# A k-nearest-neighbour graph convolution on one core: another engine writes the adjacency, and tiles are released one step sooner

## The chip, the cores and the metric

The kernel runs on one core of one Trainium2 chip. The metric is the device time of an execution in microseconds (us), the median of several runs. A core has five engines, each with a queue of its own that it works through in order: TensorE (PE in the profile; PEld is its weight load), VectorE (DVE), ScalarE (ACT), GpSimd (POOL) and SyncE (SP), which here only starts DMAs. They meet at semaphores: an instruction waits until a semaphore has reached a value, and raises another when it is done.

## What is computed

The input is four images of 128 channels and 32 x 32 points. After a group normalisation (32 groups of 4 channels) each image is a graph of N = 1024 nodes:

```python
emb  = x_flat @ dist_w.T                      # 32 numbers a node
d2   = sq[:, :, None] + sq[:, None, :] - 2 * emb @ emb.T
idx  = top_k(-sqrt(clip(d2, 0)), 24)          # 24 nearest nodes of each node
adj  = (one of the 24) & (dist <= 10) | eye   # N x N, zeros and ones
X    = x_flat @ fc_w.T + fc_b
Dv, De = row sums, column sums of adj
out  = ((adj / De) @ adj.T / Dv) @ X + x_flat # then batch norm over all images, Silu
return x + out
```

## The kernel before

An image is cut into 8 tiles of 128 nodes; the 32 tiles of the four images are numbered k = 0 to 31, and k is also the step in which VectorE finds the threshold of tile k. A tile goes through the engines so:

- **Keys.** `fill_key` (TensorE, L381) multiplies the tile's operands with all 1024 nodes of its image, in two halves of 512; a key is minus half the squared distance. `drain_key` (ScalarE, L587) copies the halves to SBUF. Keys are made four steps ahead.
- **Threshold.** `limit` (VectorE) takes the 8 largest of each of 16 chunks (L809), then in three rounds (L824, L829) the 24th largest of these, and writes `thr` (L835). The chunks of the next tile are worked between the rounds.
- **Adjacency.** `mark` (ScalarE, L595) compares key with threshold by Sign, 128 x 1024, with the row sum in `cs`. `adjacency` (GpSimd) clips the row sum to `low` (L708), for the flag, and turns sign into zeros and ones, H (L713).
- **Flag.** `flag` (TensorE, L388) adds `low` over the 128 rows with a matmul in float32, which the profile shows as two passes. `read_flag` (VectorE, L849) copies the sum, and `release` (L855 to L860) branches: where a row holds more than 24, `pick` rebuilds the tile by a slow path; else the tile is released, by raising `h_ready` and `key_used`.
- **Scatter.** `scatter` (TensorE, L406) multiplies the tile's H with three bfloat16 pieces of X, 24 matmuls of 128 x 128, and adds to `pt` over the 8 tiles of the image. A DMA on SP's queue writes the transposed tile into HT.
- **Image boundary.** When all 8 tiles are scattered, `scale_t` (VectorE, L894 to L900) divides `pt` by the column sums. `t_high`, `t_residual`, `t_middle`, `t_low` (ScalarE and GpSimd) cut the result into three pieces. `pt` is free for the next image behind `scale_t`.
- **Gather.** `gather` (TensorE, L435) multiplies these pieces with HT: 48 matmuls of 512 columns for an image, spread over the steps of the next images by the table `GATHER`. `out_part` (VectorE, L929) and `residual` (GpSimd, L699) follow.

Between these stand the parts of the coming images: `embed` (L344) and `norms` (L355) on TensorE, with `squares`, `copy_left` and `copy_right` on ScalarE; `normalise` on GpSimd; `fill_x` (L368) with `drain_x`, `x_middle`, `x_low`. Each engine's order is written out by hand, step by step. In step k TensorE runs `fill_key` of tile k + 4, the scatter of the tiles released in VectorE's step k - 1, `embed`, `norms` or `fill_x` where due, the flag of tile k - 1, and the step's gather matmuls. ScalarE begins step k with `mark` of tile k - 1.

`LAG` = 3 says that VectorE releases tile k - 3 in step k; in the last image it releases tile k - 2. `SCALE_STEP` says in which step of an image `scale_t` of the image before stands: 3, 3 and, in the last image, 2. The gather of image b - 1 begins two steps behind it (one in the last image), with 10, 10, 10 matmuls in one image and 6, 6, 6 or 9, 9 in the next.

At the end: batch-norm statistics (`bn_aggr`, L995), a root (ScalarE, L651), a reciprocal and the affine numbers (VectorE), Silu over all four images (ScalarE, L654), the last addition (VectorE) and nine stores. The roots of the group normalisation (L529) are ScalarE's too.

Of the kernel before, what the change touches and what calls it, by code (L numbers as in the profile page):

```python
# [28 lines left out]
SIGNS = 3  # L29
# [3 lines left out]
LAG = 3  # L33
AHEAD = 4

SCALE_STEP = {1: LAG, 2: LAG, 3: LAG - 1}

# [18 lines left out]
FULL = N - 2 * NEAREST  # L56
UNDER = P * FULL - 0.5
UNDER_BITS = int(np.float32(UNDER).view(np.int32))

KEY_SCALE = float(np.nextafter(np.float32(1), np.float32(0)))  # L60
# [3 lines left out]
LOWEST = -3.0e38  # L64

HIGHEST = -1.0e-20
# [26 lines left out]
def build(nc, x, fc_wT, fc_b, dist_wide, gamma, beta, const, norm_rows, inv_rows, out):  # L93
    ctx = ExitStack()
    with ctx:
# [6 lines left out]
        def sem(name):  # L102
# [16 lines left out]
        gn_sd = sb("gn_sd", [P, B])  # L119
        gn_rs = sb("gn_rs", [P, B])  # L120
        eps_col = sb("eps_col", [P, 1])
        warm = sb("warm", [P, 1])
# [18 lines left out]
        low = sb("low", [P, THRS])  # L141
        least = sb("least", [P, 1])
        work = sb("work", [P, N])
        sign = sb("sign", [P, SIGNS, N], BF16)
# [3 lines left out]
        picked = sb("picked", [P, 1])  # L148
# [17 lines left out]
        names = ("const_in d_in w_in x_in0 x_in1 x_in23 out_done setup ones_cols gstat gmean gdm gvar gsd gscale "  # L166
                 "xn0_ready xn_ready filled drained po_filled po_drained e_sq n_filled l_made r_made norm_out norm_in "
                 "x_hi x_res x_mid "
                 "x_lo limited signed lowered flagged flag_read clipped noise_made key_used h_ready h_used t_scaled t_hi t_res "
# [141 lines left out]
        def _(pe):  # L311
# [72 lines left out]
            def flag(k):  # L384
                pe.wait_ge(s["lowered"], k + 1)
                if k >= FLAGS:
                    pe.wait_ge(s["flag_read"], k - FLAGS + 1)
                pe.matmul(flag_at(k), low[:, k % THRS:k % THRS + 1], cst[:, C_ONE:C_ONE + 1], start=True,  # L388
                          stop=True).then_inc(s["flagged"], 1)

            def scatter(k):
                b, t = divmod(k, TILES)
                if t == 0:
                    pe.wait_ge(s["x_lo"], 2 * (b + 1))
                    if b == 0:
# [13 lines left out]
                mm.then_inc(s["h_used"], 1)  # L409
# [107 lines left out]
        def _(act):  # L517
# [7 lines left out]
            act.activation(warm[:, :], eps_col[:, :], ACT.Sqrt)  # L525

            def group_sd(k, a, z):
                act.wait_ge(s["gvar"], k + 1)
                act.activation(gn_sd[:, a:z], g_sums[k][:, B:B + z - a], ACT.Sqrt, bias=eps_col[:, :]).then_inc(s["gsd"], 1)  # L529
# [59 lines left out]
            def mark(k):  # L589
# [25 lines left out]
            group_sd(0, 0, 1)  # L615
# [3 lines left out]
            group_sd(1, 1, 2)  # L619
# [5 lines left out]
            for b in range(B):  # L625
                for t in range(TILES):
# [3 lines left out]
                    if k == 2:  # L630
                        group_sd(2, 2, B)
# [18 lines left out]
            act.wait_ge(s["stats_done"], 1)  # L650
            act.activation(bn_s[:, 0:1], bn_mv[:, 1:2], ACT.Sqrt, bias=eps_col[:, :]).then_inc(s["bn_sd"], 1)  # L651
# [6 lines left out]
        def _(pool):  # L658
            pool.memset(filler[:, :], 1.0).then_inc(s["filler_set"], 1)  # L659
            pool.memset(eps_col[:, :], GN_EPS).then_inc(s["setup"], 1)  # L660

# [40 lines left out]
            def adjacency(k):  # L702

                b, t = divmod(k, TILES)
                pool.wait_ge(s["signed"], k + 1)
# [22 lines left out]
            self_noise(0)  # L728
            pool.wait_ge(s["gscale"], 2)
# [6 lines left out]
            for b in range(B):  # L736
                for t in range(TILES):
                    k = b * TILES + t
                    if k > 0:
                        adjacency(k - 1)  # L740
# [4 lines left out]
                    if k == 4:  # L745
                        pool.wait_ge(s["gscale"], 3)
# [14 lines left out]
            adjacency(ALL - 1)  # L761
            for h in range(2):
                residual(B - 2, h)

        @block.vector
        def _(dve):
# [31 lines left out]
            def group_inverse(k, a, z):  # L798
                dve.wait_ge(s["gsd"], k + 1)
                dve.reciprocal(gn_rs[:, a:z], gn_sd[:, a:z]).then_inc(s["gscale"], 1)  # L800
# [12 lines left out]
            def limit(k):  # L813
# [9 lines left out]
                for r in range(3):  # L823
# [3 lines left out]
                    if r < 2:  # L827
                        dst = cwork[:, r, :]
                        replaced = signal(dve.match_replace(dst, top[:, r, :], src, 2 * FIRST_OUT))  # L829
# [32 lines left out]
            def pick(k):  # L862
# [19 lines left out]
                then(dve.tensor_reduce(picked[:, :], H[:, k % HS, :], AX.X, ALU.add))  # L882
                then(dve.tensor_scalar(cs[:, b, t:t + 1], picked[:, :], -2.0, float(N), ALU.mult, ALU.add))
# [58 lines left out]
            group_inverse(0, 0, 1)  # L942
# [17 lines left out]
            for b in range(B):  # L960
                for t in range(TILES):
# [4 lines left out]
                    if k == 3:  # L966
                        group_inverse(2, 2, B)
# [30 lines left out]
            dve.wait_ge(s["stats_done"], 1)  # L998
# [5 lines left out]
            link(dve.reciprocal(bn_s[:, 1:2], bn_s[:, 0:1]))  # L1004
# [33 lines left out]
```

## Time and profile before

| | |
|---|---|
| median of 3 runs | 198.05 us (194.03 to 201.93) |
| the profiled execution's own time | 196.93 us |
| its span in the profile | 194.9 us |
| mean granted clock of TensorE | 0.954 |

The span runs from the first instruction of the profile to the last. The rows below are of this one execution. In a timeline row stand the start in us from the span's start, the duration in us, the engine, the line, the operation, out<-in with the number of columns, and, in brackets, how long the engine was idle before and which event ended that. Rows of equal instructions that follow one another are merged (x24). A wait for several semaphores is put down to the one that came last; "remote" is written where no instruction of the profile accounts for the moment.

### The profile page before, as it was taken

Reading aid. Unit: us, or ns where it says so; the run is one execution under the profiler, and the core shown is the slowest. Engines: PE = TensorE matmul, PEld = TensorE weight load, DVE = VectorE, ACT = ScalarE, POOL = GpSimd, SP = SyncE. Lnnn points to the kernel's source line nnn. Section 1 sums busy time; section 2 is a strip of 40 time slices with the busy share of each in tenths; the row PEclk is TensorE's granted clock in tenths of the full one; section 3 lists DMA queues with packets and bytes.
Section 4 is the critical chain, followed back from the end, with each engine's and each line's share of the span. In section 5 each row is a group of like instructions: output and inputs, shape, how many; then the busy total and the mean of one; then the engine's idle time right before and its main releaser. Section 6 shows DMA issues by size and latency. Waiting matters only on the chain.

```text
span 194.9 us, 4418 instructions
## 1 busy us (share of the span) xinstructions
PE 168.0 (86%) x1353; PEld 98.6 (51%) x1365; DVE 153.6 (79%) x910; ACT 109.3 (56%) x191; POOL 90.3 (46%) x128
## 2 busy tenths in 40 slices
PE   7888997989799968799999899999989999999300
PEld 2323522565357536455557555557547557947200
DVE  1666999999999209899988599978879987598663
ACT  2046769996767919964453796444458332070291
POOL 1003436489752881872222399985209953600000
PEclk9999999999969996999999999999999999999855
DMA  5801000463256403244343535353363935500038
GB/s 176 316 8 1 2 3 1 60 98 67 55 82 86 56 0 111 56 71 93 57 56 54 57 111 96 71 108 57 56 54 40 174 60 113 108 0 3 0 138 294
DMA packets 44411, 14.85 MB, mean 76 GB/s; under 512 B 41816, under 2 KB 42456, under 8 KB 44384
## 3 DMA queue, kind: packets, MB, share of 16 engines
q1 hardware_dynamic: 43520, 14.14, 37.4%
q10 hardware_dynamic: 864, 0.40, 0.8%
q8 instruction: 11, 0.18, 0.4%
q14 instruction: 16, 0.13, 0.3%
HBM read 4.02 MB, written 2.13 MB: 32 GB/s over the span
## 4 chain that ended last, share of the span: by engine, by line
PE 73%; ACT 14%; DVE 5%; issue 3%; another core or an unknown queue 2%; POOL 1%; ACTq 1%; DVEq 0%; POOLq 0%
PE pt L406 22%; PE pg L381 17%; PE po L435 15%; PE pt L435 5%; PE po L344 3%; ACT key L587 3%; PE pt L456 3%; PE po L368 3%; ACT left L537 3%; ACT sign L595 3%; DVE xn L1010 2%; PE misc L388 1%; PE po L355 1%; ACT right L543 1%
## 5 line engine op out<-in xcount | busy, mean ns | idle before, releaser
L809 DVE MAX8 cand<-key 128x8 f32<-128x64 f32 x512 | 81.0, 210 | 0.7
L406 PEld LDWEIGHTS pt<-xp,H 128*128 128x128 bf16 x768 | 46.3, 100 | 17.9 <-issue 14.7
L587 ACT ACTIVATE key<-pg 128x512 f32<-128x512 f32 x64 | 34.7, 592 | 36.8 <-PE pg L381 32.1
L406 PE MATMUL pt<-xp,H 128*128 128x128 bf16 (+1 forms) x768 | 51.2, 224 | 0.0
L381 PE MATMUL pg<-right,left 64*128 64x512 f32 x128 | 42.0, 656 | 7.2 <-ACT key L587 6.4
L595 ACT ACTIVATE sign<-key,thr 128x1024 bf16<-128x1024 f32 x32 | 36.7, 1146 | 10.1 <-DVE thr L835 9.6
L713 POOL TENSOR_SCALAR H<-sign 128x1024 bf16<-128x1024 bf16 x32 | 33.5, 1046 | 2.5
L435 PE MATMUL po<-HT,tp 128*128 128x512 bf16 x134 | 31.6, 379 | 1.4 <-issue 1.3
L708 POOL TENSOR_SCALAR low<-cs 128x1 f32<-128x1 f32 x32 | 6.0, 188 | 55.2 <-ACT sign L595 54.5
L381 PEld LDWEIGHTS pg<-right,left 64*128 64x128 f32 x128 | 12.7, 186 | 17.2 <-issue 7.7
L435 PEld LDWEIGHTS po<-HT,tp 128*128 128x128 bf16 x144 | 12.9, 98 | 13.7
L824 DVE MAX8 top<-cwork 128x8 f32<-128x128 f32 x64 | 17.7, 276 | 0.1
L824 DVE MAX8 top<-cand 128x8 f32<-128x128 f32 x32 | 9.2, 288 | 5.4 <-DVE cand L809 3.7
L456 PE MATMUL pt<-filler 128*128 128x512 bf16 x32 | 10.7, 474 | 1.4 <-POOL filler L659 1.3
L435 PE MATMUL pt<-HT,tp 128*128 128x256 bf16 (+1 forms) x71 | 10.4, 307 | 0.5 <-ACT tp L603 0.5
L675 POOL TENSOR_TENSOR xr<-x,xp 128x512 f32<-128x512 f32 x8 | 9.1, 1132 | 2.8 <-ACT xp L577 2.8
L894 DVE TENSOR_SCALAR rde<-pt 128x6 f32<-128x6 f32 (+1 forms) x8 | 0.9, 157 | 10.9 <-remote 8.2
L682 POOL TENSOR_TENSOR xp<-xr,xp 128x512 bf16<-128x512 f32 x8 | 9.0, 1127 | 0.1
L388 PEld LDWEIGHTS misc<-cst,low 128*1 128x1 f32 x64 | 2.7, 81 | 12.5 <-issue 6.3
L344 PE MATMUL po<-xn,dW 128*64 128x512 f32 x32 | 7.7, 603 | 1.5 <-DVE xn L945 0.8
L435 PEld LDWEIGHTS pt<-HT,tp 128*128 128x128 bf16 x72 | 7.0, 98 | 3.8 <-issue 0.4
L829 DVE MATCH_REPLACE8 cwork<-top,cand 128x128 f32<-128x128 f32 x32 | 8.8, 276 | 0.0
(87 smaller groups left out, 187.3 us busy)
## 6 DMA issues: line engine op xcount, KB each, us to landing
out<-xn SPq DMA_DIRECT2D x7, 256.0 KB, 2.2
dvb<-inv_rows SPq DMA_DIRECT2D x3, 512.0 KB, 4.6
x_sb<-x SPq DMA_DIRECT2D x1, 1024.0 KB, 6.0
x_sb<-x SPq DMA_DIRECT2D x1, 512.0 KB, 3.4
HT<-H SPq DMA_TRANSPOSE x32, 3.2
x_sb<-x ACTq DMA_DIRECT2D x1, 256.0 KB, 3.3
x_sb<-x SPq DMA_DIRECT2D x1, 256.0 KB, 3.5
out<-xn SPq DMA_DIRECT2D x2, 128.0 KB, 2.5
```

The costliest lines, as they stand in the source:

```text
L344: mm = pe.matmul(po[rows, h, :], dW[:, rows], xn[:, b, half * HALF:(half + 1) * HALF], start=True, stop=False, skip_group_check=True)
L381: pe.matmul(pg[:, h, :], left[rows, b % 2, at:at + P], right[rows, b % 2, :], start=True, stop=True).then_inc(s["filled"], 1)
L406: mm = pe.matmul(pt[:, j // T_BLOCKS, at:at + wide], lhs, x_cols(b, t, q, wide), start=(t == 0 and j % T_BLOCKS == 0 and q == 0), stop=(t ...
L435: mm = pe.matmul(out_bank(b, part), tp[:, b % 2, q, j * C:(j + 1) * C], HT[:, b % 2, j, a:z], start=(j == 0 and q == 0), stop=(j == TILES ...
L456: pe.matmul(pt[:, 1, :], filler[:, 0:P], filler[:, :], start=True, stop=True, skip_group_check=True)
L587: act.activation(key[:, k % KEYS, cols], pg[:, h, :], ACT.Copy).then_inc(s["drained"], 1)
L595: act.activation(sign[:, k % SIGNS, :], key[:, k % KEYS, :], ACT.Sign, scale=-KEY_SCALE, bias=thr[:, k % THRS:k % THRS + 1], accum_out=cs[ ...
L675: pool.tensor_tensor(x_tiles(xr32, h), x_tiles(x32, h), x_piece(b, h, 0), ALU.subtract)\
L682: pool.tensor_tensor(x_piece(b, h, 2), x_tiles(xr32, h), x_piece(b, h, 1), ALU.subtract)\
L713: pool.tensor_scalar(H[:, k % HS, :], sign[:, k % SIGNS, :], -1.0, -0.5, ALU.add, ALU.mult)\
L809: ins = dve.max(cand[:, k % 2, c, :], key[:, k % KEYS, c * CHUNK:(c + 1) * CHUNK])
L824: found = signal(dve.max(top[:, r, :], src))
```

## The change

- ScalarE's `mark` writes H itself, by a Sigmoid whose scale is about 2 to the 80th, so that it is 0 or 1; the threshold on VectorE comes out already scaled. GpSimd's pass over sign, the tile `sign` and the semaphore `clipped` go. `mark` of tile k now waits until H's buffer is free: the scatter and the transpose of tile k - 8.
- `cs` holds the count of a row. `low` is 1 where the count is at most 24.5, in bfloat16, and the flag is a bfloat16 matmul with a column of ones.
- `LAG` is 2 in all images and `SCALE_STEP` is 2; the gather of an image begins one step sooner, with 10, 10, 10, 10 matmuls in one image and 4, 4 in the next (the last image keeps 8, 10, 10, 10, 10).
- ScalarE takes one root only, at the start, and then loads the table set for Sigmoid. The other roots become an addition of eps on VectorE and a power of -1/2 on GpSimd. At the end ScalarE loads the set for Silu by a one-column activation behind `spread_copy`.

```diff
-LAG = 3
+LAG = 2
-SCALE_STEP = {1: LAG, 2: LAG, 3: LAG - 1}
+SCALE_STEP = {1: LAG, 2: LAG, 3: LAG}
-UNDER = P * FULL - 0.5
+UNDER_BITS = int(np.float32(P - 0.5).view(np.int32))
+STEEP = 2.0 ** 80
+KEY_SCALE = float(np.nextafter(np.float32(STEEP), np.float32(0)))
...
-            for t in range(2 if b + 1 == B - 1 else 3):
+            for t in range(2):
                 if b + 1 < B:
-                    GATHER[b + 1, t] = (b - 1, 9 if b + 1 == B - 1 else 6)
+                    GATHER[b + 1, t] = (b - 1, 4)
...
-        RELEASE.update({k: [k - LAG + 1] for k in range(ALL - TILES, ALL)})
-        RELEASE.update({ALL - TILES - 1: [ALL - TILES - 4, ALL - TILES - 3], ALL - 2: [ALL - 4, ALL - 3], ALL - 1: [ALL - 2],
-                        ALL: [ALL - 1]})
+        RELEASE.update({ALL - 2: [ALL - 4, ALL - 3], ALL - 1: [ALL - 2], ALL: [ALL - 1]})
...
             def flag(k):
                 pe.wait_ge(s["lowered"], k + 1)
+                if k == 0:
+                    pe.wait_ge(s["setup"], 3)
...
-                pe.matmul(flag_at(k), low[:, k % THRS:k % THRS + 1], cst[:, C_ONE:C_ONE + 1], start=True,
+                pe.matmul(flag_at(k), low[:, k % THRS:k % THRS + 1], ones_b[:, :], start=True,
                           stop=True).then_inc(s["flagged"], 1)
...
-                        pe.wait_ge(s["gsd"], 3)
+                        pe.wait_ge(s["geps"], 2)
...
-                    if k < LAG:
+                    if k <= LAG:
                         keep_busy(3)
...
-            def group_sd(k, a, z):
+            def first_sd():
...
+                act.activation(warm[:, 1:2], eps_col[:, :], ACT.Sigmoid)
...
-                if k >= SIGNS:
-                    act.wait_ge(s["clipped"], k - SIGNS + 1)
-                act.activation(sign[:, k % SIGNS, :], key[:, k % KEYS, :], ACT.Sign, scale=-KEY_SCALE,
-                               bias=thr[:, k % THRS:k % THRS + 1], accum_out=cs[:, b, t:t + 1]).then_inc(s["signed"], 1)
+                if k >= HS:
+                    act.wait_ge(s["h_used"], k - HS + 1)
+                    act.wait_ge(ht_in[k % HS], 16 * (k // HS))
+                act.activation(H[:, k % HS, :], key[:, k % KEYS, :], ACT.Sigmoid, scale=KEY_SCALE,
+                               bias=thr[:, k % THRS:k % THRS + 1], accum_out=cs[:, b, t:t + 1]).then_inc(s["marked"], 1)
...
-            act.wait_ge(s["stats_done"], 1)
-            act.activation(bn_s[:, 0:1], bn_mv[:, 1:2], ACT.Sqrt, bias=eps_col[:, :]).then_inc(s["bn_sd"], 1)
+            act.activation(warm[:, 2:3], eps_col[:, :], ACT.Silu)
...
+            def group_inverse(k, a, z):
+                pool.wait_ge(s["setup"], 2)
+                pool.wait_ge(s["geps"], k)
+                pool.tensor_tensor(gn_rs[:, a:z], gn_sd[:, a:z], minus_half[:, a:z], ALU.pow).then_inc(s["gscale"], 1)
...
-            def adjacency(k):
+            def settled_rows(k):
...
-                pool.tensor_scalar(low[:, k % THRS:k % THRS + 1], cs[:, b, t:t + 1], float(FULL), -float(N), ALU.min,
-                                   ALU.max).then_inc(s["lowered"], 1)
-                if k >= HS:
-                    pool.wait_ge(s["h_used"], k - HS + 1)
-                    pool.wait_ge(ht_in[k % HS], 16 * (k // HS))
-                pool.tensor_scalar(H[:, k % HS, :], sign[:, k % SIGNS, :], -1.0, -0.5, ALU.add, ALU.mult)\
-                    .then_inc(s["clipped"], 1)
+                pool.tensor_scalar(low[:, k % THRS:k % THRS + 1], cs[:, b, t:t + 1], NEAREST + 0.5, None, ALU.is_le)\
+                    .then_inc(s["lowered"], 1)
...
+            pool.wait_ge(s["stats_done"], 1)
+            pool.tensor_tensor(bn_s[:, 1:2], bn_s[:, 0:1], minus_half[:, 0:1], ALU.pow).then_inc(s["bn_sd"], 1)
...
+            def group_eps(k, a, z):
+                dve.wait_ge(s["gvar"], k + 1)
+                dve.tensor_scalar(gn_sd[:, a:z], g_sums[k][:, B:B + z - a], GN_EPS, None, ALU.add).then_inc(s["geps"], 1)
...
-                dve.tensor_scalar(thr[:, k % THRS:k % THRS + 1], top[:, 2, 7:8], LAST_IN, noise[:, b, t:t + 1],
-                                  ALU.max, ALU.min).then_inc(s["limited"], 1)
+                dve.tensor_scalar(thr[:, k % THRS:k % THRS + 1], top[:, 2, 7:8], noise[:, b, t:t + 1], -STEEP,
+                                  ALU.min, ALU.mult).then_inc(s["limited"], 1)
...
                 dve.wait_ge(s["flag_read"], k + 1)
-                dve.wait_ge(s["clipped"], k + 1)
...
             group_scale(1, 1, 2)
+            group_eps(1, 1, 2)
             dve.wait_ge(s["x_in23"], 16)
             group_stats(2, 3)
-            group_inverse(1, 1, 2)
             candidates(0, range(CHUNKS))
...
-            dve.bn_aggr(bn_mv[:, :], bn_st[:, :, :]).then_inc(s["stats_done"], 1)
+            link(dve.bn_aggr(bn_mv[:, :], bn_st[:, :, :]))
+            dve.tensor_scalar(bn_s[:, 0:1], bn_mv[:, 1:2], BN_EPS, None, ALU.add).then_inc(s["stats_done"], 1)
...
-            link(dve.reciprocal(bn_s[:, 1:2], bn_s[:, 0:1]))
```

## Rows read from the trace of the kernel before

**Rows 1.** The page, part 1: busy us (share of the span) xinstructions of each engine.

```profile
PE 168.0 (86%) x1353; PEld 98.6 (51%) x1365; DVE 153.6 (79%) x910; ACT 109.3 (56%) x191; POOL 90.3 (46%) x128
```

**Rows 2.** Stretches: length, busy us of each engine, granted clock, DMA share, GB/s.

```profile
76.00:78.00 2.00, 2.00 (x22) 2.00 (x19) 1.94 (x16) 1.88 (x4) 0.98 (x2) 0.50 0.12 43
...
80.00:90.00 10.00, 9.84 (x81) 5.45 (x81) 9.45 (x68) 6.23 (x12) 7.30 (x12) 1.00 0.47 77
...
140.00:150.00 10.00, 9.28 (x87) 5.84 (x87) 8.00 (x45) 6.29 (x12) 4.90 (x8) 1.00 0.41 33
```

**Rows 3.** Timeline, first image: thresholds of tiles 7 and 8, flag of tile 7.

```profile
47.80 0.20 DVE L835 TENSOR_SCALAR thr<-top,noise 128x1 f32<-128x1 f32 x1
...
51.65 0.21 DVE L835 TENSOR_SCALAR thr<-top,noise 128x1 f32<-128x1 f32 x1
...
59.45 0.19 PE L388 MATMUL misc<-cst,low 128*1 128x1 f32 x2
```

**Rows 4.** Timeline, first image boundary: scatter 7, scale_t, drain 15, TensorE's next work.

```profile
67.75 1.53 PE L406 MATMUL pt<-xp,H 128*128 128x129 bf16 x24
...
72.95 0.23 DVE L894 TENSOR_SCALAR rde<-pt 128x6 f32<-128x6 f32 x2 [8.23 <-remote]
72.99 1.08 ACT L587 ACTIVATE key<-pg 128x512 f32<-128x512 f32 x2 [4.38 <-remote]
...
73.73 1.87 PE L381 MATMUL pg<-right,left 64*128 64x512 f32 x4 [2.26 <-ACT key L587]
...
75.54 2.76 PE L406 MATMUL pt<-xp,H 128*128 128x129 bf16 x24
...
79.32 1.61 PE L381 MATMUL pg<-right,left 64*128 64x512 f32 x4 [0.90 <-ACT key L587]
```

**Rows 5.** Timeline, third image boundary: thresholds 26 and 27, scatter 23, scale_t.

```profile
139.01 0.19 DVE L835 TENSOR_SCALAR thr<-top,noise 128x1 f32<-128x1 f32 x1
...
141.08 1.52 PE L406 MATMUL pt<-xp,H 128*128 128x129 bf16 x24
...
142.64 0.23 DVE L894 TENSOR_SCALAR rde<-pt 128x6 f32<-128x6 f32 x2 [1.45 <-PE pt L406]
...
146.84 0.20 DVE L835 TENSOR_SCALAR thr<-top,noise 128x1 f32<-128x1 f32 x1
```

**Rows 6.** Instruction groups by shape: count, busy us, mean ns of one, idle before.

```profile
L595 ACT ACTIVATE sign<-key,thr 128x1024 bf16<-128x1024 f32 x32 | 36.7, 1146 | 10.1 <-DVE thr L835 9.6 <-ACT right L543 0.4
...
L713 POOL TENSOR_SCALAR H<-sign 128x1024 bf16<-128x1024 bf16 x32 | 33.5, 1046 | 2.5
...
L699 POOL TENSOR_TENSOR xn<-prod,xn 128x512 f32<-128x512 f32 x6 | 7.6, 1273 | 1.4 <-DVE prod L929 1.4
...
L726 POOL TENSOR_TENSOR noise<-noise,vast 128x8 f32<-128x8 f32 x4 | 0.8, 203 | 0.3
```

**Rows 7.** The chain that ended last: start us, us, what; one wait, flag, gather.

```profile
43.24 0.68 issue
...
82.42 0.12 PE misc L388 x2
...
87.49 2.27 PE po L435 x10
```

**Rows 8.** Timeline, start: ScalarE's first squares, VectorE's inverse of image 1, embed(1).

```profile
10.41 0.60 ACT L533 ACTIVATE esq<-po 128x512 f32<-128x512 f32 x1 [2.50 <-PE po L344]
...
16.45 0.16 DVE L800 RECIPROCAL gn_rs<-gn_sd 128x1 f32<-128x1 f32 x1 [1.84 <-ACT gn_sd L529]
...
25.04 1.94 PE L344 MATMUL po<-xn,dW 128*64 128x512 f32 x8
```

**Rows 9.** Timeline, tail, ScalarE: root behind bn_aggr, table load, Silu.

```profile
183.81 0.29 ACT L651 ACTIVATE bn_s<-bn_mv,eps_col 128x1 f32<-128x1 f32 x1 [9.55 <-DVE bn_mv L995]
...
184.12 1.28 ACT L654 ACT_TABLE_LOAD   x1
...
185.42 5.48 ACT L654 ACTIVATE xn<-xn,bn_s 128x512 f32<-128x512 f32 x7
```

More of the change, by code:

```diff
@@ L28 @@
 HS = TILES
-SIGNS = 3
 THRS = 4
@@ L52 @@
 FIRST_OUT = -float(np.nextafter(np.float32(-2 * LAST_IN), np.float32(200))) / 2
-FULL = N - 2 * NEAREST
-UNDER = P * FULL - 0.5
-UNDER_BITS = int(np.float32(UNDER).view(np.int32))
-KEY_SCALE = float(np.nextafter(np.float32(1), np.float32(0)))
+UNDER_BITS = int(np.float32(P - 0.5).view(np.int32))
+STEEP = 2.0 ** 80
+KEY_SCALE = float(np.nextafter(np.float32(STEEP), np.float32(0)))
 SELF_NOISE = 2.0 ** -11
 SELF_MOST = 49.0
-LOWEST = -3.0e38
-HIGHEST = -1.0e-20
+LOWEST = -2.5e14
+HIGHEST = -1.0e-7
 C_GROUP, C_IDENT, C_SQ, C_LR = 0, P, 2 * P, 3 * P
@@ L119, in build @@
         gn_sd = sb("gn_sd", [P, B])
+        minus_half = sb("minus_half", [P, B])
         gn_rs = sb("gn_rs", [P, B])
         eps_col = sb("eps_col", [P, 1])
-        warm = sb("warm", [P, 1])
+        warm = sb("warm", [P, 3])
         filler = sb("filler", [P, HALF], BF16)
@@ L140, in build @@
         thr = sb("thr", [P, THRS])
-        low = sb("low", [P, THRS])
+        low = sb("low", [P, THRS], BF16)
+        ones_b = sb("ones_b", [P, 1], BF16)
         least = sb("least", [P, 1])
         work = sb("work", [P, N])
-        sign = sb("sign", [P, SIGNS, N], BF16)
         H = sb("H", [P, HS, N], BF16)
@@ L147, in build @@
         cs = sb("cs", [P, B, TILES])
-        picked = sb("picked", [P, 1])
         rdv = sb("rdv", [P, B, TILES])
@@ L164, in build @@
         misc = ps("misc", [P, HALF])
-        names = ("const_in d_in w_in x_in0 x_in1 x_in23 out_done setup ones_cols gstat gmean gdm gvar gsd gscale "
+        names = ("const_in d_in w_in x_in0 x_in1 x_in23 out_done setup ones_cols gstat gmean gdm gvar gsd geps gscale "
                  "xn0_ready xn_ready filled drained po_filled po_drained e_sq n_filled l_made r_made norm_out norm_in "
                  "x_hi x_res x_mid "
-                 "x_lo limited signed lowered flagged flag_read clipped noise_made key_used h_ready h_used t_scaled t_hi t_res "
+                 "x_lo limited marked lowered flagged flag_read noise_made key_used h_ready h_used t_scaled t_hi t_res "
                  "t_mid t_lo rdv_ready rdv_out dvb_in spread dvb_made o_ready o_used y_ready step slow_step stats_done bn_sd "
@@ L524, in _ @@
             act.wait_ge(s["setup"], 1)
-            act.activation(warm[:, :], eps_col[:, :], ACT.Sqrt)
-            def group_sd(k, a, z):
-                act.wait_ge(s["gvar"], k + 1)
-                act.activation(gn_sd[:, a:z], g_sums[k][:, B:B + z - a], ACT.Sqrt, bias=eps_col[:, :]).then_inc(s["gsd"], 1)
+            act.activation(warm[:, 0:1], eps_col[:, :], ACT.Sqrt)
+            def first_sd():
+                act.wait_ge(s["gvar"], 1)
+                act.activation(gn_sd[:, 0:1], g_sums[0][:, B:B + 1], ACT.Sqrt, bias=eps_col[:, :]).then_inc(s["gsd"], 1)
+                act.activation(warm[:, 1:2], eps_col[:, :], ACT.Sigmoid)
             def squares(b):
@@ L613, in spread_copy @@
                     act.activation(dvb[:, b % 2, cols], pg[:, h, :], ACT.Copy).then_inc(s["dvb_made"], 1)
-            group_sd(0, 0, 1)
+            first_sd()
             squares(0)
@@ L618, in _ @@
             drain_key(0, 0)
-            group_sd(1, 1, 2)
             drain_key(0, 1)
@@ L660, in _ @@
             pool.memset(eps_col[:, :], GN_EPS).then_inc(s["setup"], 1)
+            pool.memset(minus_half[:, :], -0.5).then_inc(s["setup"], 1)
+            pool.memset(ones_b[:, :], 1.0).then_inc(s["setup"], 1)
+            def group_inverse(k, a, z):
+                pool.wait_ge(s["setup"], 2)
+                pool.wait_ge(s["geps"], k)
+                pool.tensor_tensor(gn_rs[:, a:z], gn_sd[:, a:z], minus_half[:, a:z], ALU.pow).then_inc(s["gscale"], 1)
             def normalise(b):
@@ L728, in _ @@
             self_noise(0)
+            group_inverse(1, 1, 2)
             pool.wait_ge(s["gscale"], 2)
@@ L739, in _ @@
                     if k > 0:
-                        adjacency(k - 1)
+                        settled_rows(k - 1)
                     if k in X_MIDDLE:
@@ L745, in _ @@
                     if k == 4:
+                        group_inverse(2, 2, B)
                         pool.wait_ge(s["gscale"], 3)
@@ L760, in _ @@
                         residual(1, t - TILES + 3)
-            adjacency(ALL - 1)
+            settled_rows(ALL - 1)
             for h in range(2):
                 residual(B - 2, h)
+            pool.wait_ge(s["stats_done"], 1)
+            pool.tensor_tensor(bn_s[:, 1:2], bn_s[:, 0:1], minus_half[:, 0:1], ALU.pow).then_inc(s["bn_sd"], 1)
         @block.vector
@@ L796, in group_scale, with first_inverse @@
                 ins.then_inc(s["gdm"], 1)
-            def group_inverse(k, a, z):
-                dve.wait_ge(s["gsd"], k + 1)
-                dve.reciprocal(gn_rs[:, a:z], gn_sd[:, a:z]).then_inc(s["gscale"], 1)
+            def first_inverse():
+                dve.wait_ge(s["gsd"], 1)
+                dve.reciprocal(gn_rs[:, 0:1], gn_sd[:, 0:1]).then_inc(s["gscale"], 1)
+            def group_eps(k, a, z):
+                dve.wait_ge(s["gvar"], k + 1)
+                dve.tensor_scalar(gn_sd[:, a:z], g_sums[k][:, B:B + z - a], GN_EPS, None, ALU.add).then_inc(s["geps"], 1)
             def candidates(k, chunks):
@@ L828, in limit @@
                         dst = cwork[:, r, :]
-                        replaced = signal(dve.match_replace(dst, top[:, r, :], src, 2 * FIRST_OUT))
+                        replaced = signal(dve.match_replace(dst, top[:, r, :], src, LAST_IN))
                         ahead(4 * r + 2, 4 * r + 4)
@@ L881, in pick @@
                 then(dve.tensor_tensor(blk, blk, ident_b[:, :], ALU.max))
-                then(dve.tensor_reduce(picked[:, :], H[:, k % HS, :], AX.X, ALU.add))
-                then(dve.tensor_scalar(cs[:, b, t:t + 1], picked[:, :], -2.0, float(N), ALU.mult, ALU.add))
+                then(dve.tensor_reduce(cs[:, b, t:t + 1], H[:, k % HS, :], AX.X, ALU.add))
                 dve.sem_clear(s["slow_step"])
@@ L915, in invert_dv @@
             def invert_dv(b):
-                link(dve.tensor_scalar(rdv[:, b, :], cs[:, b, :], -0.5, N / 2, ALU.mult, ALU.add))
-                link(dve.tensor_scalar(rdv[:, b, :], rdv[:, b, :], DEG_EPS, None, ALU.max))
+                link(dve.tensor_scalar(rdv[:, b, :], cs[:, b, :], DEG_EPS, None, ALU.max))
                 dve.reciprocal(rdv[:, b, :], rdv[:, b, :]).then_inc(s["rdv_ready"], 1)
@@ L941, in _ @@
             group_scale(0, 0, 1)
-            group_inverse(0, 0, 1)
+            first_inverse()
             dve.wait_ge(s["gscale"], 1)
@@ L966, in _ @@
                     if k == 3:
-                        group_inverse(2, 2, B)
+                        group_eps(2, 2, B)
                     for kk in RELEASE[k]:
```

5 lines of the change are left out of this document (1 added, 4 removed).

## The prediction

> **What bounds the kernel now.** I read the totals first, then stretches, then single stages. TensorE is busy 168.0 of 194.9 us, VectorE 153.6, ScalarE 109.3, GpSimd 90.3 [rows 1]; no total says which one paces which stage. In the stretches [rows 2] the reader is to see TensorE busy 9.84 of 10 us from 80 to 90 and still 9.28 from 140 to 150, the granted clock at 1.00 (2.4 GHz): there the time is TensorE's own work, and only its work or its idle gaps can be gained. In the first image VectorE paces itself: the thresholds of tiles 7 and 8 stand 3.85 us apart (47.80, 51.65). But tile 7's flag runs on TensorE at 59.45, 11.65 us after its threshold, three VectorE steps [rows 3]. So VectorE runs ahead of TensorE by all that a lag of three allows.
>
> That lead is given back at the image boundary, where VectorE's scale_t must see the last scatter of the image before. At the first boundary VectorE stands still for 8.23 us; at the third, which already releases two behind, for 1.45 [rows 4, 5]. The 8.23 has two parts. The scatter of tile 7 ended at 67.75 + 1.53 = 69.28, yet scale_t began at 72.95, and ScalarE, waiting for a matmul too, resumed at 72.99 [rows 4]. At the third boundary scatter ended at 141.08 + 1.52 = 142.60 and scale_t began at 142.64 [rows 5]. So once in this execution TensorE's semaphores came 72.95 - 69.28 = 3.7 us late. I call this **the pause**; nothing in the code asks for it. Behind it TensorE was idle 2.26 us, then ran at a granted 0.50 (1.2 GHz) [rows 2, 4]: a scatter of 24 matmuls took 2.76 us there against 1.53 [rows 4]; and it waited 0.90 more at 79.32 for ScalarE [rows 4].
>
> **GpSimd's part leaves.** 32 passes that made H from sign, 1046 ns each, 33.5 us, go. GpSimd is busy under half the span [rows 1, 6], and a flag needs only the tiny pass ahead of the big one, so I take 0 for this. ScalarE writes H itself: I price a sigmoid of 128x1024 as the sign of the same shape, 1146 ns [rows 6]; if it cost a tenth more, ScalarE's 32 would add 3.7 us of its own time, mostly beside TensorE. The new wait stands in front of that activation: tile k needs scatter and transpose of tile k-8. Behind it in ScalarE's queue are the key drains, and behind those TensorE's next fills. Tile k-8 was scattered five steps before, so it costs 0; were it late, each us would reach TensorE.
>
> **Releases and what moves with them.** Each release, its transpose on SP's queue and its scatter come one step earlier; scale_t, the t pieces on ScalarE and GpSimd, the inverse row's DMAs and the first gather of each image move by one step too. On SP each norm DMA is placed behind a tile one later, released one step sooner: the same instant, 0. The work of TensorE is the same; what may change is where it idles. Three places:
> - At 43.24 it idled 0.68 us ahead of embed(2), waiting for normalise(2) [rows 7]. Now tiles are scattered a step sooner and TensorE comes later to embed(2), which covers the wait: gain 0.7 (0 to 0.7).
> - At the first boundary, with the pause taken out, the ScalarE chain (two operand copies, mark, third copy, t pieces, drain) still leaves TensorE short of work for some 2 us: recorded idle there is 2.26 + 0.90 = 3.16 [rows 4]. A gather of ten, 2.27 us [rows 7], now stands in just that step, and its operands are made a step earlier. I take 2.1 (0 to 3.16).
> - At the third boundary nothing changes in kind, but only four gather matmuls precede it in each of two steps in place of nine, so TensorE arrives sooner than VectorE is ready: a loss. It lies between 0 and what the boundary lengthens VectorE's step by, 146.84 - 139.01 = 7.83 against 3.85, 4.0 us [rows 3, 5]. I take 0.5, since two behind left TensorE idle there only 10 - 9.28 = 0.72 [rows 2].
>
> VectorE's lead shrinks by one step; the queue behind its flag read is the tail of the next tile's candidates and the release. It now waits for TensorE in each gather step. That costs nothing while TensorE is full, which is the cover; without it see the third rival.
>
> **Flags in bf16.** A flag is two passes, 0.12 us on the chain [rows 7]; one pass is an estimate of 0.06. About 28 flags stand in TensorE-bound steps: 28 x 0.06 = 1.7 (0 to 28 x 0.12 = 3.4).
>
> **The start.** The group deviations of images 1 to 3 leave ScalarE for an addition on VectorE and a power on GpSimd. No row shows a power: nearest are an 8-column GpSimd pass, 203 ns, and its longest, 1273 ns [rows 6]. I take 0.2, as the operand is one or two columns; at 1.3 the first normalise still has slack, since the inverse of before stood at 16.45 and TensorE's embed(1), which reads that image, begins at 25.04 [rows 8]. VectorE now waits for the variance ahead of the statistics that it did beside that wait: of the 1.84 us idle before 16.45 [rows 8] nothing changes but the order, so its first candidates come some 0.5 late. TensorE and ScalarE, not VectorE, pace the end of image 0, so 0 (0 to 0.5). ScalarE loads the sigmoid set in the 2.50 us it idles before 10.41 [rows 8]: 1.28 for the load [rows 9] and 0.2 fit, cost 0.
>
> The Trainium skill (ScalarE: Activation LUTs, section What ACT_TABLE_LOAD costs) puts a switch of sets at about 2.66 us, load and drain together. By that the added load and its 0.2 would overrun the 2.50 by some 0.4 us, and the sum below would lose 0.4; the load of before at 184.12 was followed by its activation 1.30 us later [rows 9], so no such drain shows here.
>
> **The tail.** From the root's start, right behind bn_aggr (183.81), to the first Silu (185.42) pass 1.61 us: root 0.29, then table load 1.28 [rows 9]. The Silu load moves into ScalarE's idle 9.55 [rows 9], which hides it whole; uncovered it is 1.28. What is late next is the scale: an addition and two more one-column VectorE operations of about 0.2 each [rows 3], the power 0.2, and three handoffs at 0.04, as from scatter to scale_t [rows 5]: an estimate of 0.9. Gain 0.7; with a power of 1.3, a loss of 0.4.
>
> **The sum** goes against this execution, 196.93 us, 2.0 beyond its span and 1.1 under the median of 198.05 (194.03 to 201.93): 0.7 + 2.1 - 0.5 + 1.7 + 0.7 = 4.7, so **192.2**, with a pause somewhere as in this execution. I don't move it to the median, since the runs shown scatter by more than this gap. About 2% of 198.05, 4.0 us, is what a measurement can tell from no change: below 194.1 is faster, above 202.0 slower.
>
> **Rivals.**
> 1. *The pause goes.* It struck where all queues met, and the runs shown stand about 4 us apart, as if each had none, one or two; but it may be chance. For: moving scale_t ahead of embed(3) shortens the pile-up. Against: nothing in the rows names its cause. 192.2 - 3.7 = **188.5**.
> 2. *The gaps only move.* ScalarE's chain after each norms is untouched, so TensorE idles elsewhere: neither the 0.7 nor the 2.1 is won; half of the flags (0.85) and no tail remain: 196.9 - 0.85 = **196.1**. For: in image 0 mark, drains and copies stand in one queue. Against: the gather fills that step.
> 3. *The lead was needed.* If TensorE waits out VectorE's longer boundary step, 4.0 us, at each of three boundaries, 192.2 + 12 = **204.2**, slower. It decides as soon as VectorE's two-step lead is shorter than the 4.0 us of extra work. For: each gather step now holds VectorE back. Against: the third boundary has run so already, with 0.72 idle [rows 2].
> 4. *It doesn't do what it says*: the steep sigmoid's row sums fall on the wrong side and tiles take VectorE's slow path, some eleven passes over 1024 columns; at the 1.05 to 1.15 us that such a pass takes on GpSimd and ScalarE [rows 6] that is 12 us a tile: **204** with one tile. The kernel before shows no slow path, and the new test is the same count.
>
> **How the numbers follow.** Forecast 0.45, its own range 190.0 to 194.8; pause gone 0.20; gaps move 0.24; lead 0.07; slow path 0.04. Low end 187.5: rival 1 with a us less. High end 198: rival 2 with a slow power and a lost gap. That leaves out the last two and some of the edges, under 0.2. Faster: 0.38 of the forecast's 0.45 lies under 194.1, plus 0.20, is 0.58; slower 0.11; the rest 0.31.
>
> **What would show it.** Right: one pass per flag; scale_t's waits at the boundaries 1 to 3 us; TensorE over 9.8 of 10 through the gather steps; no idle ahead of embed(2); GpSimd near 57 us; Silu within 1.0 us of bn_aggr; three table loads, none in the loop. Wrong: TensorE idle at each boundary for a us or more with VectorE named, ScalarE's sigmoid waiting for scatter or a transpose, a power of a us or more, or half clock in new places.

## The result

The changed kernel takes 200.88 us (median of 10 runs, 199.04 to 203.38) against 198.68 before (10 runs, 194.03 to 201.93). The ratio is 1.028, 95% interval 1.020 to 1.036: the kernel got **slower**, where 192.2 and faster were forecast; whether it is slower by 2% stays unclear, since the interval begins at that bound. Ratios, and the medians in brackets in the table of pairs, are taken from undisturbed runs (each kernel's within 1.5% of its fastest), the other medians from all runs.

The page of after, part 1 (busy us of each engine) and part 4 (shares of the chain that ended last):

```profile
PE 169.7 (84%) x1322; PEld 98.8 (49%) x1333; DVE 163.7 (81%) x919; ACT 110.8 (55%) x191; POOL 60.2 (30%) x101
...
PE pt L405 17%; PE pg L378 15%; PE po L434 11%; PE po L341 4%; PE po L365 3%; ACT H L596 3%; PE pt L455 3%; ACT left L537 3%; ACT key L587 2%; PE po L352 2%; DVE work L883 2%; DVE top L882 2%; DVE xn L1012 2%; POOL xn L703 1%; POOL tr L692 1%
```

GpSimd fell from 90.3 to 60.2 us, as the change says; but VectorE rose by 10.1 us [rows 1], and L882 and L883 stand in the chain. Before had no instruction from those lines: they are `pick`, the slow path. Timeline of after, VectorE, from the threshold of tile 15 to that of tile 16:

```profile
88.37 0.20 DVE L842 TENSOR_SCALAR thr<-top,noise 128x1 f32<-128x1 f32 x1
89.77 0.15 DVE L856 COPY least<-misc 1x1 f32<-1x1 f32 x1 [1.20 <-PE misc L387]
...
90.72 0.68 DVE L879 TENSOR_SCALAR key<-key 128x1024 f32<-128x1024 f32 x1
91.44 1.23 DVE L882 MAX8 top<-key 128x8 f32<-128x1024 f32 x1
...
92.78 1.21 DVE L883 MATCH_REPLACE8 work<-top,key 128x1024 f32<-128x1024 f32 x1
94.02 1.23 DVE L882 MAX8 top<-work 128x8 f32<-128x1024 f32 x1
...
99.19 1.22 DVE L885 TENSOR_TENSOR H<-key,work 128x1024 bf16<-128x1024 f32 x1
...
100.71 1.22 DVE L888 TENSOR_REDUCE cs<-H 128x1 f32<-128x1024 bf16 x1
102.44 0.29 DVE L831 MAX8 top<-cand 128x8 f32<-128x128 f32 x1 [0.51 <-DVE cs L888]
...
104.82 0.20 DVE L842 TENSOR_SCALAR thr<-top,noise 128x1 f32<-128x1 f32 x1
```

The step from one threshold to the next takes 16.45 us, where a step of before took 3.85 [rows 3]. This happens in step 15, which releases tile 13, and nowhere else. TensorE in the same stretch:

```profile
96.84 1.13 PE L378 MATMUL pg<-right,left 64*128 64x512 f32 x4
102.31 2.76 PE L405 MATMUL pt<-xp,H 128*128 128x129 bf16 x24 [4.34 <-DVEq L865]
```

It waits 4.34 us for the release (L865), then scatters at a granted clock of 0.50 (1.2 GHz; so from 102 to 105): 2.76 us in place of 1.53, as in rows 4.

### The profile page after: what moved, and what is told of

It reads as the page before. It is cut to its first block, busy times and chain, and to the rows that moved or that the text cites. A ratio compares the mean times of both kernels' runs of the same rounds, so it can differ in the third digit from the quotient of the medians.

```text
span 201.0 us, 4280 instructions
## 1 busy us (share of the span) xinstructions
PE 169.7 (84%) x1322; PEld 98.8 (49%) x1333; DVE 163.7 (81%) x919; ACT 110.8 (55%) x191; POOL 60.2 (30%) x101
## 4 chain that ended last, share of the span: by engine, by line
PE 58%; issue 13%; ACT 12%; DVE 10%; POOL 5%; DVEq 1%; ACTq 0%; POOLq 0%
PE pt L405 17%; PE pg L378 15%; PE po L434 11%; PE po L341 4%; PE po L365 3%; ACT H L596 3%; PE pt L455 3%; ACT left L537 3%; ACT key L587 2%; PE po L352 2%; DVE work L883 2%; DVE top L882 2%; DVE xn L1012 2%; POOL xn L703 1%; POOL tr L692 1%
## 5 line engine op out<-in xcount | busy, mean ns | idle before, releaser
L405 PEld LDWEIGHTS pt<-xp,H 128*128 128x128 bf16 x768 | 45.7, 99 | 21.9 <-issue 12.9
L596 ACT ACTIVATE H<-key,thr 128x1024 bf16<-128x1024 f32 x32 | 36.6, 1145 | 16.7 <-DVE thr L842 16.2
L434 PE MATMUL po<-HT,tp 128*128 128x512 bf16 x135 | 33.2, 391 | 2.3 <-issue 1.4
L712 POOL TENSOR_SCALAR low<-cs 128x1 bf16<-128x1 f32 x32 | 6.8, 214 | 88.7 <-ACT H L596 88.3
L378 PEld LDWEIGHTS pg<-right,left 64*128 64x128 f32 x128 | 12.4, 188 | 14.5 <-ACT key L587 5.9
L856 DVE COPY least<-misc 1x1 f32<-1x1 f32 x32 | 4.9, 154 | 8.4 <-PE misc L387 7.7
L434 PE MATMUL pt<-HT,tp 128*128 128x256 bf16 (+1 forms) x71 | 10.4, 307 | 0.7 <-DMA HT<-H 0.7
L651 ACT ACTIVATE xn<-xn,bn_s 128x512 f32<-128x512 f32 (+2 forms) x7 | 5.5, 865 | 9.5 <-DVE bn_s L1008 9.5
L387 PEld LDWEIGHTS misc<-ones_b,low 128*1 128x1 bf16 x32 | 2.5, 79 | 14.3 <-POOL low L712 7.0
L537 ACT ACTIVATE left<-po,cst 128x512 f32<-128x512 f32 x8 | 6.2, 771 | 5.0 <-PE po L352 5.0
L387 PE MATMUL misc<-ones_b,low 128*1 128x1 bf16 x32 | 5.3, 164 | 4.3 <-POOL low L712 4.2
```

The source lines that it names most:

```text
L378: pe.matmul(pg[:, h, :], left[rows, b % 2, at:at + P], right[rows, b % 2, :], start=True, stop=True).then_inc(s["filled"], 1)
L434: mm = pe.matmul(out_bank(b, part), tp[:, b % 2, q, j * C:(j + 1) * C], HT[:, b % 2, j, a:z], start=(j == 0 and q == 0), stop=(j == TILES ...
L537: act.activation(left[:, b % 2, h * HALF:(h + 1) * HALF], po[:, h, :], ACT.Identity, scale=cst[:, C_LR:C_LR + 1], bias=cst[:, C_LR + 1:C_L ...
L596: act.activation(H[:, k % HS, :], key[:, k % KEYS, :], ACT.Sigmoid, scale=KEY_SCALE, bias=thr[:, k % THRS:k % THRS + 1], accum_out=cs[:, b ...
```

## The experiments

A calculation in double precision from the inputs, with no run of the kernel, says what is special there: row 652 of image 1 lies in tile 13, and its 24th and 25th largest keys differ by 7.7e-8 of their size, the smallest gap of all 4096 rows (the next is 2.3e-6). In float32 the two can come out equal; the row then holds 25, and the test at 24.5 sends the whole tile to `pick`. **Theory A:** the change rounds image 1's scale otherwise (addition and power in place of root and reciprocal), and that made the tie. **Theory B:** the new comparison (sigmoid, scaled threshold, row test) made it.

**First: take the tie away three ways, and put it into before.**

```diff
# e1: after, row test one higher
-... cs[:, b, t:t + 1], NEAREST + 0.5, None, ALU.is_le)
+... cs[:, b, t:t + 1], NEAREST + 1.5, None, ALU.is_le)
# e2: after, image 1's inverse as before
-            group_inverse(1, 1, 2)          # GpSimd, power
-            group_eps(1, 1, 2)              # VectorE
+                act.activation(gn_sd[:, 1:2], g_sums[1][:, B:B + 1], ACT.Sqrt, ...)
+                act.activation(warm[:, 1:2], eps_col[:, :], ACT.Sigmoid)   # moved here
+            dve.reciprocal(gn_rs[:, 1:2], gn_sd[:, 1:2]).then_inc(s["gscale"], 1)
# e3: before, image 1's inverse as after
-            group_sd(1, 1, 2)
-            group_inverse(1, 1, 2)
+            dve.tensor_scalar(gn_sd[:, 1:2], g_sums[1][:, B:B + 1], GN_EPS, None, ALU.add)
+            pool.tensor_tensor(gn_rs[:, 1:2], gn_sd[:, 1:2], minus_half[:, 1:2], ALU.pow)
# e4: e1 with LAG, SCALE_STEP, GATHER and RELEASE of before
```

e1. 

> The changed kernel with the test of a row's count moved from 24.5 to 25.5, so that a row with 25 entries is released as it is: the rebuilding of that one row by the slow path is left out, all else stays. Theory: the one passage through the slow path (11.3 us on VectorE, from 90.7 to 102.2 in the profile after) is what makes the change slower, and the rest came out as forecast: 189 to 193 us, 5% to 3% under the kernel before, and no slow path in the trace. Rival (the lag): VectorE's stall is hidden behind TensorE's work and the loss comes from releasing two behind: still 198 to 201.

e2. 

> The changed kernel with the inverse deviation of image 1 alone made as before, by ScalarE's root and VectorE's reciprocal; images 2 and 3 keep the power, the test stays at 24.5. Theory A (rounding): the power on GpSimd rounds the scale of image 1 otherwise than root and reciprocal do, and this makes the 24th and 25th key of one row of tile 13 equal, so the row counts 25: here no slow path, 189 to 194 us. Theory B (the comparison): the steep sigmoid takes in a key that Sign kept out, whatever the keys: the slow path stays, 200 to 202 us.

e3. 

> The kernel before with one thing of the change: the inverse deviation of image 1 by an addition of eps on VectorE and a power on GpSimd; Sign, lag three, flags and tail stay. Theory A (rounding): the slow path appears here too, in tile 13, some 11 us of VectorE; VectorE's lead of three steps hides a part, so 3 to 10 us over the kernel before: 201 to 209. Theory B (the comparison): no slow path, within 1 us of the kernel before.

e4. 

> As e1 (a row of 25 is released as it is, its rebuilding left out), and with LAG, SCALE_STEP, RELEASE and GATHER of the kernel before: what is left of the change is the sigmoid on ScalarE, the bfloat16 flag, the power and the early table loads. By the prediction's sum the lag and the gathers are worth 0.7 + 2.1 - 0.5 = 2.3 us: 2.3 over e1. If the gaps only move, within 0.7 of e1. If VectorE's lead was needed, 2 us or more under e1.

All on one chip, before at 199.29 (194.74 to 201.58, 7 runs): e1 **194.13** (192.31 to 195.89), e2 **197.23** (192.17 to 199.49), e3 **202.32** (200.25 to 206.62), e4 **193.21** (190.44 to 197.49). `pick` is gone from e1, e2 and e4, and it is there in e3, which has Sign and the old test (timeline of e3, VectorE):

```profile
91.40 1.23 DVE L880 MAX8 top<-key 128x8 f32<-128x1024 f32 x1
...
92.74 1.21 DVE L881 MATCH_REPLACE8 work<-top,key 128x1024 f32<-128x1024 f32 x1
...
100.67 1.22 DVE L886 TENSOR_REDUCE picked<-H 128x1 f32<-128x1024 bf16 x1
```

Theory B falls: the new comparison without the power has no slow path (e2), the old one with it has (e3). A holds both ways. (The times say less. e2's median lies between the two forecasts, its fastest run at 192.17; and before's seven runs lie so far apart that what e1 gains on it can't be read from these medians.) e1 rebuilds nothing though its row holds 25, so no row holds 26.

**Next: is it the last bit, or is the power's value off by more?** The changed kernel with another eps for image 1, which moves its scale by a bit or a few:

```diff
-... g_sums[k][:, B:B + z - a], GN_EPS, None, ALU.add)
+... g_sums[k][:, B:B + z - a], GN_EPS * (1.01 if k == 1 else 1.0), None, ALU.add)   # e11; 1.05 in e12
```

e11. 

> The changed kernel with 1.01e-5 added to image 1's variances in place of 1e-5, power and all else kept: a change of some 5e-8 of the scale, in its last bit for some channels. Theory (a tie by the last bits): other last bits, so the tie is drawn anew and most likely gone: no slow path, 193 to 196. Rival (the power is off by more than the last bit, or its own values make the rows fall wrong): the slow path stays, 199 to 203.

e12. 

> The same with 1.05e-5, a change of some 2.5e-7 of the scale: a second draw. Theory: most likely no slow path, 193 to 196. Rival: the slow path stays, 199 to 203. One of the two with the tie and one without would also be a draw; both with it would speak against the theory.

e11: 202.3 with the slow path on the same tile; e12: **193.36** without it. So the power by itself doesn't make the row fall wrong: a shift of the scale by 2.5e-7 clears it, one of 5e-8 didn't. The shift hardly moves the gap (7.8e-8 and 7.9e-8 of the key by the same calculation), which speaks for the rounding, drawn anew. How far the power's values lie from root and reciprocal was not measured.

The pair, one run each, also prices the slow path, since the kernels differ in nothing else. Thresholds of tiles 15, 16 and 31, e11 and then e12:

```profile
87.47 0.20 DVE L843 TENSOR_SCALAR thr<-top,noise 128x1 f32<-128x1 f32 x1
...
103.91 0.20 DVE L843 TENSOR_SCALAR thr<-top,noise 128x1 f32<-128x1 f32 x1
...
168.25 0.21 DVE L843 TENSOR_SCALAR thr<-top,noise 128x1 f32<-128x1 f32 x1
```

```profile
85.51 0.19 DVE L843 TENSOR_SCALAR thr<-top,noise 128x1 f32<-128x1 f32 x1
...
89.59 0.19 DVE L843 TENSOR_SCALAR thr<-top,noise 128x1 f32<-128x1 f32 x1
...
159.94 0.21 DVE L843 TENSOR_SCALAR thr<-top,noise 128x1 f32<-128x1 f32 x1
```

The step costs 16.44 - 4.08 = 12.4 us more. The next fifteen give 70.35 - 64.34 = 6.0 back. Part of that is shown: with VectorE late, flags hold it up less (waits at the flag's copy, `least`: 11.9 us in e12, 8.3 in e11). Net **6.4 us**, with the half clock behind the stall in it (a granted 0.70 from 102 to 106). The 1.96 us by which e11 is late at tile 15 stand ahead of the slow path: from 76 to 82 e11 has a granted clock of 0.72, e12 of 1.00.

**The lead.** e1 and e4 set two against three behind, in favour of three. Three more pairs:

```diff
# e5: e2 with the schedule of before      e7: e2 again, beside e5
# e9: e5, e10: e2, both without the early load:
-                act.activation(warm[:, 1:2], eps_col[:, :], ACT.Sigmoid)
# e6: before with after's schedule alone
-LAG = 3
+LAG = 2
-SCALE_STEP = {1: LAG, 2: LAG, 3: LAG - 1}
+SCALE_STEP = {1: LAG, 2: LAG, 3: LAG}
...
-                    GATHER[b + 1, t] = (b - 1, 9 if b + 1 == B - 1 else 6)
+                    GATHER[b + 1, t] = (b - 1, 4)
...
-        RELEASE.update({k: [k - LAG + 1] for k in range(ALL - TILES, ALL)})
...
# e8: e5 and, per tile, behind the row test:
+                pool.tensor_scalar(idle[:, 1, :], idle[:, 0, :], -1.0, -0.5, ALU.add, ALU.mult)
```

e5. 

> The changed kernel with image 1's inverse by ScalarE's root and VectorE's reciprocal, and with the release, the step of scale_t and the gather table of the kernel before; nothing is left out. Theory (the last bits of image 1's scale alone made the extra passes, and a lead of two gains nothing over three): no pass of the slow path, 191 to 195 us, as the run with the lead of three and the test at 25.5 (193.2). Rival (the root on ScalarE, between two key drains of the start, costs time of its own): about 197, as the first run with that root showed as its median (197.2).

e6. 

> The kernel before with only the release two behind, scale_t in step 2 and four gather matmuls in the same image; Sign, GpSimd's pass and all else stay. The prediction's terms for this part (embed 0.7, first boundary 2.1, third -0.5) would make it 2.3 us faster than the kernel before, some 197 against 199.3. Theory (VectorE's lead is too short, so TensorE idles 1 us more in each of the stretches of gather steps): 0 to 3 us slower, 199 to 202, with VectorE's steps stretched to about 4.9 us in the gather steps and scale_t hardly waiting. The rival in which the lead was needed in full: 12 us slower, 211.

e7. 

> The changed kernel with only image 1's inverse by root and reciprocal, lead of two, timed beside the same with a lead of three; nothing is left out. Theory (a lead of two loses 1 to 2 us against three): 194 to 197, 1 to 2 us above the kernel with the lead of three. Rival (the lead makes no difference): equal within 0.5 us. The prediction (a lead of two gains 2.3): 2.3 us below it.

e8. 

> The kernel with the lead of three and the root, and on GpSimd, behind each tile's row test, a pass over 128 x 1024 bfloat16 from one idle buffer to another, of the same form as the pass that made H; its result isn't used. The prediction (GpSimd's passes cost 0, since a flag needs only the tiny pass ahead): the same as without, within 0.5 us; GpSimd busy some 33 us more. Rival (the pass delays GpSimd's other work, the next row test, t's pieces and the residual, or slows VectorE or ScalarE beside it): 2 to 4 us slower, with GpSimd named in the waits of TensorE or ScalarE.

e9. 

> The kernel with the lead of three and image 1's root, without the one-column sigmoid behind that root: the table set is then loaded at the first mark, where VectorE paces the stage and keys lie four tiles ahead; nothing is left out. Theory (the load behind the root held up a key drain of the start by 0.9 us, TensorE idled 1.03 us there and then ran at a granted 0.57 to 0.58): 1 to 2 us faster than with it (195.0), so 193 to 194, and the clock stays at 1.00 from 20 to 24 us. Rival (the half clock at the start comes and goes by itself): equal, 195.

e10. 

> The same with the lead of two, the changed kernel's own schedule; nothing is left out. Theory (the lead of two wins back the waits for ScalarE's keys at the first boundary, and loses as much where the flag waits for GpSimd's row test): equal to the lead of three within 1 us, TensorE waiting some 3 us for keys and 4 for the row test against 6 and 2. The prediction (the lead of two gains 2.3): 191. Rival (it loses 2 us, as the runs with the test at 25.5 had it at a like clock): 195 to 196.

| pair (median us) | three behind | two behind |
|---|---|---|
| test at 25.5 (e4, e1) | 193.21 (191.50) | 194.13 (193.58) |
| root, early load (e5, e7) | 195.01 (194.45) | 195.61 (195.02) |
| root, late load (e9, e10) | 194.93 (192.94) | 195.80 (195.19) |
| kernel before (before, e6) | 199.02 (197.90) | 199.97 (199.86) |

Two behind is slower in all four, by 0.6 to 1.0 us, in brackets by 0.6 to 2.3; e6 has a ratio to before of 1.011 (1.006 to 1.016). No pair alone settles a us; together they rule out the 2.3 us gained. The traces agree. From the threshold of tile 1 to that of tile 31 e10 takes 2.45 us longer than e9 at the same clock, and TensorE idles 9.28 us of it in place of 7.38; e7 takes 1.6 longer than e5, e1 2.1 longer than e4. This stretch (length, busy us and instructions of TensorE, its weight load, VectorE, ScalarE and GpSimd, granted clock, DMA share, GB/s), e9, then e10:

```profile
25.69:157.76 132.07, 124.69 (x1085) 73.56 (x1082) 114.83 (x774) 86.71 (x153) 50.48 (x80) 1.00 0.41 72
```

```profile
28.48:163.00 134.52, 125.24 (x1086) 73.21 (x1083) 114.76 (x773) 86.81 (x153) 50.41 (x80) 1.00 0.45 70
```

What moves is in the view of waits of TensorE (engine, tile, line <- releaser: us in total, times, longest); before, then e6:

```profile
PE pg L381 <- ACT key L587: 6.4, 9, 2.3
PE misc L388 <- POOL low L708: 1.9, 3, 1.0
```

```profile
PE misc L386 <- POOL low L706: 6.1, 5, 1.9
PE pg L379 <- ACT key L585: 2.9, 5, 1.0
```

The same of e9, then e10:

```profile
PE pg L380 <- ACT key L592: 5.1, 8, 2.0
PE misc L389 <- POOL low L718: 2.5, 3, 1.4
```

```profile
PE misc L387 <- POOL low L716: 4.7, 4, 2.2
PE pg L378 <- ACT key L590: 2.8, 5, 1.0
```

The waits for ScalarE's keys shrink, by 3.5 us in e6 and 2.3 in e10, as forecast for the boundary. In their place TensorE stands at the flag, waiting for `low`: 4.2 us more in e6, 2.2 more in e10. These two rows alone nearly cancel; in e10's stretch a wait of 0.7 ahead of `fill_x` and 0.9 ahead of gathers, which e9 hasn't, make up the rest. And VectorE, which waited at the boundaries, now waits for flags; e9 (three behind), then e10:

```profile
DVE rde L904 <- PE pt L407: 6.4, 4, 3.6
```

```profile
DVE least L859 <- PE misc L387: 12.5, 13, 1.3
```

**GpSimd's pass** (e8): median 198.81 against e5's 195.01; ratios to before 0.989 (0.976 to 1.002) and 0.982 (0.971 to 0.992). Inconclusive: the intervals overlap. In e8's profiled run TensorE waits for the same things as in e5 (keys 5.7 us in both, row test 2.1 and 2.2), while its busy time is 172.2 against 168.5 at a lower clock, 0.934 against 0.958. So no wait for the pass shows at a lead of three; whether it brings on the lower clock is open.

**The early load** (e9 against e5): no gain shown, 194.93 and 195.01. The two ran in different jobs, where before's fastest runs were 192.34 and 195.77, so neither times nor ratios can be set against each other. The granted clock (the third number from the right) after the start, from 17 us: e5, then e10, which has no load there:

```profile
17.00:20.00 3.00, 1.97 (x7) 0.59 (x4) 2.97 (x17) 2.26 (x5) 1.91 (x4) 1.00 0.00 0
20.00:22.00 2.00, 2.00 (x10) 1.93 (x10) 2.00 (x17) 0.78 (x2) 0.00 (x0) 0.57 0.00 0
```

```profile
17.00:20.00 3.00, 3.00 (x7) 1.00 (x4) 2.96 (x17) 1.36 (x3) 1.74 (x4) 0.50 0.00 0
20.00:22.00 2.00, 2.00 (x7) 1.30 (x7) 2.00 (x16) 1.03 (x2) 0.00 (x0) 0.50 0.00 0
```

My theory that the held-up drain brings on the half clock isn't borne out: e10 has it without the load, and e9, where TensorE's work up to there is the same, stays at 1.00 from 17 to 24. The load isn't needed for it. What did show in e5 is TensorE's idle 1.03 us from 17 to 20, behind the load, where e9 idles 0.20.

**The best version.** e5 leaves nothing out and takes 0.982 (0.971 to 0.992) of before on its chip, where the changed kernel itself wasn't run. On the chip of e9, where before took 197.99 as a median, e9's ratio is 0.999 (0.992 to 1.005), its median 194.93. That is a gain of 0 to 2%, not told apart from none by the bound of 2%. With the lead of two and no slow path the ratios are 0.988 (0.978 to 0.998) for e7 and 1.009 (1.003 to 1.015) for e10: without the tie, the change as planned shows no clear gain either.

## Why the prediction was wrong

**The failed step is the price of the slow path, rival 4**, given 0.04, and there the sentence "the new test is the same count". The count is the same; the keys that are counted are not. The prediction put the power down as a time (0.2 us) and never as a value. The rival itself named the wrong cause, the steep sigmoid: e2 keeps the sigmoid and has no slow path. I wrote that the kernel before shows no slow path, which was true and no evidence: the margin was one row, 7.7e-8 wide, and an edit to the rounding of image 1's scale can draw it anew (e12 did, e11 kept the tie). That the margin is so narrow could have been computed beforehand, as it was afterwards, from the inputs alone. The rival's own price was near: nine wide passes of 0.68 to 1.23 us, 10.4 us, and with what lies between them a step longer by 12.4, against "12 us a tile". But 6.4 reach the end in the pair of e11 and e12, not 12, in part since a lead of two makes VectorE wait anyway.

**A second step failed: the lead.** Forecast was a gain of 2.3 us; measured is a loss of 0.6 to 2.3. Without the slow path the times do lie near the forecast of 192.2: e12 193.36 (one run), e1 194.13, both in its own range of 190.0 to 194.8; e7, e10 and e2, which also go back to the root, took 195.6 to 197.2, above it. But that nearness is luck in part, since the forecast went from one execution of 196.93 and before itself took as little as 192.34 in a later job. The terms:

- *First boundary +2.1, embed(2) +0.7, third -0.5.* The waits for keys shrink (5.1 to 2.8 us, e9 to e10), but the net is that loss. What I missed is that an earlier scatter also brings TensorE earlier to the flag, whose chain threshold, mark, row test is not shortened; the waits for `low` show it (2.5 to 4.7). The wait ahead of embed(2), for which the profile names no releaser, went from 0.7 to 0.5 in e12 and e10. Rival 3 had the right sign, the wrong place and too high a price (12): VectorE hardly waits at the boundary (`rde` 0.9 us in all in e12), but a little at many flags (`least` 11.9).
- *GpSimd's H pass, taken as 0*, holds at a lead of three by e8's waits, though e8's times don't settle it. At two it wasn't tested alone: e6, with the pass, waits 6.1 us for `low`, profiled runs without it 2.5 to 4.7, but they differ in more than the pass.
- *Sigmoid as sign:* 1145 ns a pass, against 1146. No wait for H's buffer shows.
- *Flags 1.7:* groups by shape, 32 instructions in place of before's 64 (6.1 us, 164 ns), of the same mean:

```profile
L387 PE MATMUL misc<-ones_b,low 128*1 128x1 bf16 x32 | 5.3, 164 | 4.3 <-POOL low L712 4.2
```

  0.8 us in all, so 0.7 for 28 flags: the two passes overlapped.
- *Start 0:* held. The power took 0.58 us, not 0.2, inside the slack: embed(1) begins at 24.66 in e12, at 25.04 in before. VectorE's threshold of tile 1 is 0.9 late (27.00 against 26.08), more than the 0.5 allowed, but TensorE's first flag isn't late (29.36 against 29.73).
- *Tail 0.7:* 1.61 us [rows 9] became 1.27, from bn_aggr's end to the first Silu: 0.34. The power, 0.57 in place of 0.2, is the mis-sized part. Timeline of after:

```profile
189.82 0.40 DVE L999 BATCH_NORM_AGGREGATE bn_mv<-bn_st 128x2 f32<-128x54 f32 x1
...
190.49 0.57 POOL L766 TENSOR_TENSOR bn_s<-bn_s,minus_half 128x1 f32<-128x1 f32 x1 [14.09 <-DVE bn_s L1000]
...
191.49 1.52 ACT L651 ACTIVATE xn<-xn,bn_s 128x512 f32<-128x512 f32 x2 [9.53 <-DVE bn_s L1008]
```

- *Table loads:* three, each 1.283 us, none in the loop. In e5 the load starts at 16.50 and its activation at 17.79: again no drain beside it, where the Trainium skill (ScalarE: Activation LUTs, What ACT_TABLE_LOAD costs) counts 1.38 us for one; the measurement decides.

Those terms as measured, 0.3 + 0.7 less the 0.6 to 2.3 of the lead, give something between a gain of 0.4 us and a loss of 1.3. The ratios of e7 (0.988) and e10 (1.009) lie on both sides of that, with no edit between them but the early load; why they differ stays open. Whether the pause, which shows in the trace of before and not in e12, is part of before's time was not tested.

## What to carry to other kernels

A branch taken on an exact count is part of the timing: before changing how a scale is rounded, compute from the data how near the closest case lies. When a release moves a step earlier, follow every instruction that meets the engine earlier, the flag as well as the boundary; a wait that shrinks in one view is only a gain if no other row of that view grew. And a cover that holds at one lead (GpSimd's pass at three) has to be tested again at the next.

## What the runs showed of the hardware

- A power on GpSimd over 128 x 1 takes 0.57 to 0.59 us, and 0.72 to 0.74 over 128 x 2, against 0.15 to 0.16 for an addition over 128 x 1 on VectorE. Its value can differ from root and reciprocal by enough to make or break a tie between two float32 keys (e2, e3).
- A one-column matmul of float32 takes two instructions but only 0.19 us in all, against 0.16 in bfloat16.
- The granted clock drops to 0.50 (1.2 GHz) from 17 us on in some profiled runs (after, e6) and stays at 1.00 in others whose start has the same work (e12, before): no edit made here decides it. The threshold of tile 1 then comes at 28.48 in place of 27.00 (after, e12), at 28.52 in place of 26.08 (e6, before).
